# VectorE's rounds in a graph convolution written in another order, and the feed-forward's bias added by VectorE

## The chip, the core and the metric

The kernel runs on one core of a Trainium2 chip. The metric is the device time of one execution in microseconds (us); the profile is of one execution, taken by the hardware profiler. The engines are named as in the profile: PE (TensorE), DVE (VectorE), ACT (ScalarE), POOL (GpSimd) and SP (SyncE). Each has a queue of its own and the engines wait for each other on semaphores.

## The reference

The kernel computes a layer norm, a graph network of two convolutions with a residual, a second layer norm, and a feed-forward with a residual that counts for the rows with the larger routing weights alone. There are 6250 nodes of 256 numbers and 100000 edges, sorted by destination, all in 32 bit.

```python
def _gcn(x, W, b, src, dst, w, n):
    h = x @ W
    agg = jax.ops.segment_sum(w[:, None] * h[src], dst, num_segments=n)
    return agg + b
...
h = jax.nn.gelu(jnp.einsum('bkd,dh->bkh', sel, w1) + b1)
y = jnp.einsum('bkh,hd->bkd', h, w2) + b2
...
x = x + _L0_gnn_ref(_layernorm(x, axis=-1), edge_weight, L0_gnn_W1, L0_gnn_b1, L0_gnn_W2, L0_gnn_b2, L0_gnn_Wl, L0_gnn_bl, edge_index, batch0, L0_gnn_root_idx)
x = x + _L0_ffn_ref(_layernorm(x, axis=-1)[None], L0_ffn_attention_mask, L0_ffn_wr, L0_ffn_br, L0_ffn_w1, L0_ffn_b1, L0_ffn_w2, L0_ffn_b2)[0]
```

The change concerns the segment sums of both convolutions and the bias `b2` of the feed-forward.

## The kernel before, in words

**Windows, groups, rounds.** The nodes are cut into 49 windows of 128 (`NW`), each with a sum in `acc`. The edges are cut into tiles of 128; four tiles (`TG`) are a group and three groups (`QG`, numbered q0, q1 and q2) are a round. Each of the two layers runs 52 rounds (`NIT`), from the high nodes downward. A group goes through four engines. POOL issues four indirect gathers of 128 rows each (L466) into a ring of six groups, as soon as DVE has given back the slot (`group_used`, L1348). DVE builds the four one-hot matrices `S` of the group (`select`, L1254) two groups ahead (`select_ahead`). PE multiplies them with the gathered rows and sums the four products in one of the two banks of `ps_agg` (`sums`, L757; a row of the profile shows 8 records per sum). DVE adds the bank into the window's `acc` (`add_last`, L1262). Sum number i on PE waits for DVE's add call i, which frees the bank that it overwrites.

**Extra sums.** Where a group's edges belong to two windows, a second sum of the same rows is needed, with the one-hot matrices `S_more`. DVE shifts the destinations (`dmore`, L1358), builds `S_more` (L1254) and later adds once more. There are 46 of these in each layer (the profile's 92 times four selects).

**The matrix of the first 256 nodes.** In layer 0 the sources that lie in the first two windows are collected in a dense matrix. Four of its 160 tiles are built in each of rounds 1 to 40: DVE makes two one-hot matrices per tile (`hot_tiles`, L1302 and L1303, in q0), PE multiplies them (`build_tiles`, L790, behind q1's sum), and DVE adds the products at a place that it reads from a table (`add_tiles`, L1317, at the end of q2). In rounds 41 to 50 PE multiplies the finished matrix with blocks of rows (`dense_chunk`, L805), and DVE copies and adds (`copy_chunk`, L1323; `add_chunk`, L1330).

**Steps.** In 46 of the 52 rounds of a layer a finished window (number s of the step) is processed along the way. In layer 0 ACT copies it to `stage`, PE turns it (L888, q1) and multiplies it (`h_step0`, L912, in q2), ACT makes `yT`, DVE makes `zT` from it in q0 of the next round (`z_step0`), and DVE clears the slot in q2. In layer 1 DVE adds a dense block in q0 of each round (`add_block`, L1271), makes the residual and the statistics in q0 (`x1_step`, L1555 and after), the norm's factors in q1 (`norm_step`), and nothing in q2.

**The feed-forward** runs on PE in the same rounds, two windows in two rounds: in rounds of even s one down product in q1 and one in q2, in rounds of odd s one up product in each. A down product begins with a product of a single row, which puts the bias into all rows of `ps_dn` (L954, 2 records), then 16 records of L956. ACT copies `ps_dn` into `acc` (`keep_ffn`, L616), and the next down product waits for this copy (`down_kept`). After the last round a tail handles the windows that are left.

The order on each engine is the order in which the code is written; nothing reorders it. L numbers are those of the kernel before.

Of the kernel before, what the change touches and what calls it, by code (L numbers as in the profile page):

```python
# [17 lines left out]
def gnn_ffn_kernel(nc, x, src, dst, edge_weight, W1, b1, W2, b2, Wl, bl, root_idx,  # L18
# [3 lines left out]
    ds = bass.ds  # L22
# [75 lines left out]
    with ctx:  # L98
# [39 lines left out]
        fb2r = acc[0:1, 2, :]  # L138
# [202 lines left out]
        def _(sp):  # L341
# [30 lines left out]
            sp.wait_ge(build_added, NM + BPER + 1)  # L372
# [37 lines left out]
        def _(pool):  # L410
# [10 lines left out]
            for q in range(QG):  # L421
                part = slice(q * D // QG, (q + 1) * D // QG)
                pool.dma_start(fb2r[:, part], fb2[part].rearrange("(o n) -> o n", o=1)).then_inc(landed[1][q], 16)
# [60 lines left out]
        def _(act):  # L484
# [133 lines left out]
            def stage_step1(s):  # L618
# [9 lines left out]
                with act.Else():  # L628
                    nc.scalar.activation(xnT[:, :, P:2 * P], ps_h[:, 0:D].rearrange("p (k n) -> p k n", k=KC), ACT.Copy).then_inc(xnT_ready, 1)
                    keep_ffn(s)  # L630
# [9 lines left out]
            def norm_step1(s):  # L640
# [7 lines left out]
                with act.If((s & 1) < 1):  # L648
                    keep_ffn(s)
                with act.Else():  # L650
# [70 lines left out]
        def _(pe):  # L721
# [63 lines left out]
            def build_tiles(it):  # L785

                pe.wait_ge(build_added, it * BPER + 1)
# [47 lines left out]
            def edge_round(l, it, steps, s=None, matrix_work=True):  # L835
# [82 lines left out]
            for s, n in ((build_added, BPER + 1), (chunk_copied, B_IT), (dense_done, B_IT), (dense_added, B_IT + 2), (chunk_loaded[0], (B_IT - 1) * 8 + 1), (chunk_loaded[1], (B_IT - 1) * 8 + 1)):  # L918
# [32 lines left out]
            def down_part(window, c0, c1):  # L951

                if c0 == 0:
                    nc.tensor.matmul(ps_dn[:, 0:D], ones[0:1, :], fb2r, start=True, stop=False)  # L954
                for c in range(c0, c1):
                    last = nc.tensor.matmul(ps_dn[:, 0:D], hT[:, c, window * P:(window + 1) * P], fw2s[:, c, :], start=False, stop=(c == HC - 1))  # L956
# [3 lines left out]
            def down(window):  # L960
                down_part(window, 0, HC)
# [149 lines left out]
        def _(dve):  # L1111
# [186 lines left out]
            def hot_tiles(it):  # L1298

                for t in range(BPER):  # L1300
                    at = within(dve.snap(it * BPER + (t - BPER)), NM - 1)
                    V.tensor_scalar(src_hot[:, t, :], iota[:, 0:P], src_low[:, ds(at, 1)], None, ALU.is_equal)  # L1302
                    last = V.tensor_scalar(key_hot[:, t, :], iota[:, 0:KEYS], keys[:, ds(at, 1)], wc[:, ds(at, 1)], ALU.is_equal, ALU.mult)  # L1303
                last.then_inc(build_ready, 1)

            def add_tiles(it):

                dve.wait_ge(matrix_cleared, len(XCH))
                for t in range(BPER):
                    at = within(dve.snap(it * BPER + (t - BPER)), NM - 1)  # L1310
                    base = within(dve.value_load(base_row[0:1, ds(at, 1)]), MSPAN - SPAN)  # L1311
                    to = matrix[:, :, ds(base, SPAN)]
                    if t == 0:
                        dve.wait_ge(build_done, it)
                    dve.wait_ge(build_added, it * BPER + (t + 1))
                    of = up_banks[:, t // 2, t % 2 * KEYS:(t % 2 + 1) * KEYS].rearrange("p (r a) -> p a r", a=NW)
                    V.tensor_tensor(to, to, of, op=ALU.add).then_inc(build_added, 1)  # L1317

            def copy_chunk(it):

                a0 = within(dve.snap(it * -CHUNK + (NW + 1 - CHUNK + B_IT * CHUNK)), NW + 1 - CHUNK)
                dve.wait_ge(build_added, NM + BPER + 1)
                V.tensor_copy(chunk_a, xs[:, ds(a0, CHUNK), :]).then_inc(chunk_copied, 1)  # L1323

            def add_chunk(it, done):

                of = up_banks[:, ds(within(dve.snap((it + B_IT) & 1), 1), 1), :].rearrange("p b n -> p (b n)")
                dve.wait_ge(dense_done, it + 1)
# [3 lines left out]
            def edge_round(l, it, steps, matrix_work=True):  # L1332

                for q in range(QG):
# [9 lines left out]
                    else:  # L1344
                        if q == 0:
# [3 lines left out]
                    select_ahead(l, it, q)  # L1349
                    if l == 1 and q == 0:  # L1350
                        add_block(p0)
                    dve.reg_mov(pend, slot)
                    if steps and q == 0:
# [341 lines left out]
```

## Time and profile before

| | us |
|---|---|
| median of 3 runs | 2465.49 (2459.48 to 2467.07) |
| the profiled execution | 2472.53 |
| its span, first to last instruction | 2470.8 |
| PE busy | 1779.1 (72%) |
| DVE busy | 1190.3 (48%) |
| POOL busy | 1208.3 (49%) |
| ACT busy | 373.5 (15%) |

Layer 0's rounds lie between 76 and about 1131 us of the span, layer 1's between about 1190 and 2378; the stretch from 205 to 940 holds the rounds of layer 0 that both build the matrix and have steps, the stretch from 1310 to 2378 the rounds of layer 1 with steps. Busy time says how long an engine executed instructions; instructions that only set registers, branch, wait or issue a DMA are not in it, though an engine's queue needs time for them. A wait with the word issue as its releaser is time in which the engine waited for nothing that the profile shows. In a row of a timeline, the bracket at the end is the idle time ahead of the instruction and what ended it.

### The profile page before, as it was taken

To read this page: it belongs to the slowest core of one execution; us is meant where nothing else is said; L and a number is where in the kernel's file an instruction comes from. 1 tells how busy PE (TensorE), PEld (TensorE's weight loads), DVE (VectorE), ACT (ScalarE), POOL (GpSimd) and SP (SyncE) were. 2 spreads that over 40 slices of the span, in tenths; PEclk is the share of its full clock that TensorE was granted. 3 is DMA by queue.
4 is the path that set the end of the run, shared out by engine and by line. 5 is a ranking of instruction groups with operands and counts; after the bars stand their busy time and mean duration, and the time that the engine had idled before them with its cause. 6 is when DMAs were issued, how large, how long until landed. Compare 5 with 4: busy or idle time off the path is not lost.

```text
span 2470.8 us, 40077 instructions
## 1 busy us (share of the span) xinstructions
PE 1779.1 (72%) x7053; PEld 1399.0 (57%) x7054; DVE 1190.3 (48%) x4251; ACT 373.5 (15%) x930; POOL 1208.3 (49%) x1280
## 2 busy tenths in 40 slices
PE   1366676666767668778567887788787878878787
PEld 0255555555545546556345666666666666656675
DVE  6645545555444443333234445444444444454456
ACT  4400000000000000001001112111121121221231
POOL 4555555655555555562455454444445455554500
PEclk9877888888878889898779899988899999999997
DMA  7522222322222226335323222222222222222303
GB/s 213 158 72 75 76 82 77 89 79 87 80 82 81 82 86 214 117 117 173 115 80 89 72 83 79 81 72 72 68 79 81 72 86 81 83 83 81 89 1 104
DMA packets 120804, 227.96 MB, mean 92 GB/s; under 512 B 25944, under 2 KB 79640, under 8 KB 120126
## 3 DMA queue, kind: packets, MB, share of 16 engines
q0 software_dynamic: 59808, 163.13, 22.7%
q1 hardware_dynamic: 49548, 54.19, 6.9%
q10 hardware_dynamic: 11410, 10.26, 1.3%
q14 instruction: 30, 0.25, 0.0%
q8 instruction: 8, 0.13, 0.0%
HBM read 201.30 MB, written 26.19 MB: 92 GB/s over the span
## 4 chain that ended last, share of the span: by engine, by line
PE 37%; issue 22%; DVE 17%; DVEq 16%; another core or an unknown queue 6%; ACT 2%; DMA 1%; ACTq 0%; POOL 0%
PE ps_agg L757 17%; PE ps_dn L956 6%; PE ps_up L967 5%; DVE S L1254 4%; DVE S_more L1254 2%; DVEq L1254 2%; DVEq L1335 2%; DVEq L1311 2%; PE ps_agg L824 2%; DVEq L1356 2%; PE ps_dn L954 1%; PE ps_o L1000 1%; DVEq L1262 1%; DVE acc L1262 1%
## 5 line engine op out<-in xcount | busy, mean ns | idle before, releaser
L466 POOL DMA_INDIRECT ring<-conv_rows,idx x612 | 585.2, 956 | 585.8 <-DVEq L1348 415.3
L757 PE MATMUL ps_agg<-ring,S 128*128 (+1 forms) x2496 | 664.1, 415 | 238.6 <-DVE acc L1262 111.2
L466 POOL DMA_INDIRECT ring<-normed_rows,idx x600 | 576.3, 960 | 472.9 <-DVEq L1348 314.0
L757 PEld LDWEIGHTS ps_agg<-ring,S 128*128 128x128 f32 x2496 | 505.7, 208 | 352.2 <-issue 278.9
L757 PE MATMUL ps_agg<-ring,S_more 128*128 (+1 forms) x736 | 280.0, 547 | 334.3 <-DVE S_more L1254 225.0
L1262 DVE TENSOR_TENSOR acc<-acc,ps_agg x406 | 170.9, 421 | 724.9 <-PE ps_agg L757 296.5
L757 PEld LDWEIGHTS ps_agg<-ring,S_more 128*128 128x128 f32 x736 | 192.4, 274 | 408.9 <-issue 372.9
L1254 DVE TENSOR_SCALAR S<-iota,dstc,wc 128x128 f32<-128x128 int16 x1264 | 354.6, 366 | 24.8 <-issue 24.2
L956 PE MATMUL ps_dn<-fw2s,hT 128*128 128x256 f32 x848 | 220.2, 416 | 0.0
L967 PE MATMUL ps_up<-xnT,fw1s 128*128 128x256 f32 x800 | 189.1, 391 | 13.4 <-ACT hT L609 13.4
L956 PEld LDWEIGHTS ps_dn<-fw2s,hT 128*128 128x128 f32 x848 | 170.6, 207 | 44.3 <-issue 20.1
L967 PEld LDWEIGHTS ps_up<-xnT,fw1s 128*128 128x128 f32 x800 | 155.1, 197 | 38.0 <-ACT hT L609 16.4
L563 ACT ACTIVATE stage<-acc 128x256 f32 (+1 forms) x98 | 40.8, 416 | 558.3 <-DVEq L1355 528.9
L1254 DVE TENSOR_SCALAR S_more<-iota,dmore,wc 128x128 f32<-128x128 int16 x368 | 105.6, 356 | 22.3 <-issue 11.0
L1317 DVE TENSOR_TENSOR xs<-xs,ps_up 128x245 f32 x160 | 65.8, 411 | 104.1 <-issue 84.0
L1271 DVE TENSOR_TENSOR acc<-acc,ps_agg 128x512 f32<-128x512 f32 x52 | 35.7, 686 | 148.5 <-PE ps_agg L824 112.6
L573 ACT ACTIVATE xnT<-ps_t 128x256 f32<-128x256 f32 x49 | 18.8, 384 | 520.8 <-PE ps_t L888 320.3
L609 ACT ACTIVATE hT<-ps_up,fb1c 128x256 f32<-128x256 f32 (+1 forms) x212 | 81.9, 470 | 53.9 <-PE ps_up L967 35.8
L790 PE MATMUL ps_up<-hT 128*128 128x245 f32 x320 | 80.5, 397 | 2.5 <-DVE hT L1303 2.5
L912 PE MATMUL ps_h<-xnT,W1s 128*128 128x128 f32 x392 | 58.9, 299 | 26.7 <-ACT xnT L573 24.7
L790 PEld LDWEIGHTS ps_up<-hT 128*128 128x128 f32 x320 | 68.0, 214 | 14.6 <-issue 5.6
L912 PEld LDWEIGHTS ps_h<-xnT,W1s 128*128 128x128 f32 x392 | 57.7, 214 | 32.4 <-ACT xnT L573 27.1
(270 smaller groups left out, 1498.4 us busy)
## 6 DMA issues: line engine op xcount, KB each, us to landing
ring<-conv_rows,idx POOLq DMA_INDIRECT x612
ring<-normed_rows,idx POOLq DMA_INDIRECT x600
blocks<-first_matrix SPq DMA_DIRECT2D x52, 128.0 KB
blocks<-conv_rows SPq DMA_DIRECT2D x52, 128.0 KB
first_matrix<-xs SPq DMA_DIRECT2D x5, 1280.0 KB
conv_rows<-rows ACTq DMA_DIRECT2D x49, 128.0 KB
blocks<-normed_rows SPq DMA_DIRECT2D x9, 640.0 KB
xs<-in_x SPq DMA_DIRECT2D x6, 640.0 KB
```

The costliest lines, as they stand in the source:

```text
L466: pool.indirect_dma_start(out=ring[:, slot * TG + t, :], out_offset=None, in_=rows_of, in_offset=bass.IndirectOffsetOnAxis(ap=at, axis=0)) ...
L609: last = nc.scalar.activation(hT[:, b * HB + c, 0:tokens], ps_up[:, c, 0:tokens], ACT.Gelu_apprx_tanh, bias=fb1c[:, b * HB + c:b * HB + c ...
L757: last = nc.tensor.matmul(to, select[:, t, :], moving, start=(t == 0), stop=(t == TG - 1))
L790: last = nc.tensor.matmul(up_banks[:, t // 2, t % 2 * KEYS:(t % 2 + 1) * KEYS], src_hot[:, t, :], key_hot[:, t, :], start=True, stop=True)
L824: last = nc.tensor.matmul(to, block_a[:, m * P:(m + 1) * P], block_t, start=True, stop=True)
L912: last = nc.tensor.matmul(ps_h[:, c * P:(c + 1) * P], W1s[:, k, c * P:(c + 1) * P], aggT[:, k, :], start=(k == 0), stop=(k == KC - 1))
L956: last = nc.tensor.matmul(ps_dn[:, 0:D], hT[:, c, window * P:(window + 1) * P], fw2s[:, c, :], start=False, stop=(c == HC - 1))
L967: last = nc.tensor.matmul(ps_up[:, c, 0:tokens], fw1s[:, k, (b * HB + c) * P:(b * HB + c + 1) * P], of[:, k, :], start=(k == 0), stop=(k = ...
L1254: last = V.tensor_scalar(to[:, t, :], iota[:, 0:P], at, wc[:, ds(column, 1)], ALU.is_equal, ALU.mult)
L1262: V.tensor_tensor(to, to, flat(ps_agg[:, ds((i + 1) & 1, 1), 0:D]), op=ALU.add).then_inc(acc_step[l], 1)
L1311: base = within(dve.value_load(base_row[0:1, ds(at, 1)]), MSPAN - SPAN)
L1317: V.tensor_tensor(to, to, of, op=ALU.add).then_inc(build_added, 1)
```

## The change

1. In every group DVE builds `S_more`, where it is needed, right after `add_last`, and only then the `S` of two groups ahead; in layer 1 the dense block's add comes behind both.
2. The matrix tiles: two are handled in q0 and two in q1, each as two one-hot matrices followed by the add of the tile of the round before. PE builds behind q2's sum instead of q1's, ahead of `h_step0`. `add_chunk` goes from the end of q2 to q0 of the next round, `copy_chunk` to q1. The semaphores' start values follow.
3. The feed-forward's bias is copied to all 128 partitions once, by three DMAs of POOL's queue of the same number as before (128 rows each instead of one). In the rounds the down product starts without the one-row product, ACT's copy is left out, and DVE adds `ps_dn` and the bias into `acc` instead: behind `norm_step` in q1 in rounds of odd s, in q2 in rounds of even s. The tail keeps the one-row product and ACT's copy.

```diff
-                    nc.tensor.matmul(ps_dn[:, 0:D], ones[0:1, :], fb2r, start=True, stop=False)
...
+            def down_part(window, c0, c1, bias=True):
+
+                if c0 == 0 and bias:
+                    nc.tensor.matmul(ps_dn[:, 0:D], ones[0:1, :], fb2r, start=True, stop=False)
...
             def down(window):
-                down_part(window, 0, HC)
+                down_part(window, 0, HC, False)
...
-                pe.wait_ge(build_added, it * BPER + 1)
+                pe.wait_ge(build_added, it * BPER + (BPER + 1))
...
-                    if l == 0 and q == 1 and matrix_work:
+                    if l == 0 and q == QG - 1 and matrix_work:
                         first_nodes(it)
...
+            def matrix_tiles(it, q, adds):
+
+                pair = range(q * BPER // 2, (q + 1) * BPER // 2)
+                with dve.If(it < B_IT):
+                    now = within(dve.snap(it), B_IT - 1, 1)
+                    for t in pair:
+                        hot_tile(now, t)
+                        if adds:
+                            add_tile(now, t)
...
                     dve.sem_inc(group_used[l], 1)
+                    dve.reg_mov(pend, slot)
+                    if matrix == "adds" and q == 0:
+                        with dve.If(it > B_IT):
+                            add_chunk(it, p0 + 2)
+                    with dve.If(e0 < e1):
+
+                        V.tensor_scalar(dmore[:, :], dstc[:, ds(tile, TG)], float(P), None, ALU.add).then_inc(shifted[l], 1)
+                        dve.wait_ge(shifted[l], e0 + 1)
+                        select(more_ready[l], S_more[:, :, :], dmore, tile)
+
                     select_ahead(l, it, q)
                     if l == 1 and q == 0:
                         add_block(p0)
-                    dve.reg_mov(pend, slot)
...
                     if steps:
                         steps[q]()
+                    if matrix and q < 2:
+                        matrix_tiles(it, q, matrix == "adds")
...
+                with dve.If((s & 1) > 0):
+                    keep_ffn(s)
+
+            def keep_step(s):
+
+                with dve.If((s & 1) < 1):
+                    keep_ffn(s)
+
+            def keep_ffn(s):
+
+                slot = within(dve.snap(s * -1 + (NW - 1 + A0 + SKEW)), NACC - 1)
+                dve.wait_ge(down_done, s + 2)
+                V.tensor_tensor(flat(acc[:, ds(slot, 1), :]), ps_dn[:, 0:D], fb2b, op=ALU.add).then_inc(down_kept, 1)
```

**DVE, layer 0.** The adds of the matrix tiles, at the end of q2 before the change (the first two of the four that follow each other; `xs` holds the matrix, `base_row` is the table that says where a product is added):

```order
413 L1385 COMPARE_AND_BRANCH
414 L1311 ISA
415 L1311 TENSOR_LOAD base_row
416 L1315 REGISTER_ALU
417 L1317 ISA
418 L1317 TENSOR_TENSOR xs<-xs,ps_up 128x49x5
```

And after the change, in q0 of a round with a step, behind `zT` (the one-hot matrices lie in `hT`; the new lines L1300, L1301 and L1313 are the old L1302, L1303 and L1317):

```order
630 L1241 SCALAR_TENSOR_TENSOR zT<-yT 128x256
631 L1331 COMPARE_AND_BRANCH
632 L1300 ISA
633 L1300 TENSOR_SCALAR hT<-iota,routed 128x128
634 L1301 ISA
635 L1301 TENSOR_SCALAR hT<-iota,keys,wc 128x245
636 L1308 ISA
637 L1308 TENSOR_LOAD base_row
...
640 L1313 TENSOR_TENSOR xs<-xs,ps_up 128x49x5
```

Each load from the table now stands behind two one-hot instructions, and `zT` stands ahead of all matrix work, where before it came behind the one-hot matrices.

**PE, layer 0.** The build, between q1's and q2's sums before the change:

```order
226 L810 COMPARE_AND_BRANCH
227 L787 ISA
228 L790 MATMUL ps_up<-hT 128x245 x4
...
250 L888 MATMUL ps_t<-ident,stage 128x128 x2
251 L900 MATMUL ps_o<-rootrow,ones 128x256
252 L903 MATMUL ps_o<-W2s,zT 128x256 x2
...
280 L912 MATMUL ps_h<-xnT,W1s 128x128 x4
```

And after it, behind q2's sum (new L787 is the old L790, new L909 the old L912):

```order
256 L807 COMPARE_AND_BRANCH
257 L784 ISA
258 L787 MATMUL ps_up<-hT 128x245 x4
259 L807 UNCONDITIONAL_BRANCH
...
279 L905 REGISTER_ALU
280 L909 MATMUL ps_h<-xnT,W1s 128x128 x4
```

The product `ps_h`, from which ACT makes the `yT` that `zT` needs, moved behind the build.

**DVE, layer 1.** Q0 of a round with a step before the change, where `acc` 128x512 is the dense block's add:

```order
928 L1254 TENSOR_SCALAR S<-iota,dstc,wc 128x128
929 L1268 REGISTER_ALU
930 L1271 REGISTER_ALU
931 L1271 ISA
932 L1271 TENSOR_TENSOR acc<-acc,ps_agg 128x512
933 L1352 REGISTER_ALU
934 L1352 ISA
...
938 L1358 TENSOR_SCALAR dmore<-dstc 128x4
...
947 L1254 TENSOR_SCALAR S_more<-iota,dmore,wc 128x128
```

And after it (new L1251, L1268 and L1369 are the old L1254, L1271 and L1358):

```order
1074 L1369 TENSOR_SCALAR dmore<-dstc 128x4
...
1083 L1251 TENSOR_SCALAR S_more<-iota,dmore,wc 128x128
...
1092 L1251 TENSOR_SCALAR S<-iota,dstc,wc 128x128
1093 L1265 REGISTER_ALU
1094 L1268 REGISTER_ALU
1095 L1268 ISA
1096 L1268 TENSOR_TENSOR acc<-acc,ps_agg 128x512
```

`S_more` is now made before DVE waits for the dense block and the sum of the group.

## Rows read from the trace of the kernel before

**Rows 1.** The page's first part: busy time, share of the span, instructions.

```profile
span 2470.8 us, 40077 instructions
PE 1779.1 (72%) x7053; PEld 1399.0 (57%) x7054; DVE 1190.3 (48%) x4251; ACT 373.5 (15%) x930; POOL 1208.3 (49%) x1280
```

**Rows 2.** Stretches: length, then busy time by engine, granted clock, DMA.

```profile
205.00:940.00 735.00, 497.55 (x1955) 393.42 (x1956) 365.97 (x1220) 63.36 (x176) 403.25 (x422) 0.82 0.28 83
1310.00:2378.00 1068.00, 865.33 (x3522) 686.27 (x3522) 509.21 (x1936) 209.37 (x554) 511.56 (x536) 0.92 0.26 77
```

**Rows 3.** Waits of DVE, 205 to 940: total, times, longest.

```profile
DVE acc L1262 <- issue: 87.8, 61, 5.9
DVE xs L1317 <- issue: 77.6, 88, 3.0
```

**Rows 4.** Waits of DVE, 1310 to 2378.

```profile
DVE acc L1262 <- PE ps_agg L757: 138.8, 71, 6.8
DVE acc L1262 <- issue: 120.1, 73, 5.2
DVE acc L1271 <- PE ps_agg L824: 111.1, 30, 5.3
```

**Rows 5.** Waits of PE, 205 to 940.

```profile
PE ps_agg L757 <- DVE S_more L1254: 91.9, 15, 8.4
```

**Rows 6.** Waits of PE, 1310 to 2378.

```profile
PE ps_agg L757 <- DVE S_more L1254: 118.0, 35, 6.6
...
PE ps_dn L954 <- ACT acc L616: 1.0, 1, 1.0
```

**Rows 7.** Groups by line: busy, mean ns, idle before and its releasers.

```profile
L757 PE MATMUL ps_agg<-ring,S 128*128 x2472 | 656.7, 414 | 185.3 <-DVE acc L1262 111.2 <-issue 57.3 <-ACT ring L532 13.1
L757 PE MATMUL ps_agg<-ring,S_more 128*128 x728 | 278.0, 548 | 332.0 <-DVE S_more L1254 225.0 <-issue 82.1 <-DVE acc L1262 24.9
L1262 DVE TENSOR_TENSOR acc<-acc,ps_agg x406 | 170.9, 421 | 724.9 <-PE ps_agg L757 296.5 <-issue 274.0 <-remote 123.2
L1303 DVE TENSOR_SCALAR hT<-iota,keys,wc 128x245 f32<-128x245 int16 x160 | 68.5, 428 | 0.0
L1317 DVE TENSOR_TENSOR xs<-xs,ps_up 128x245 f32 x160 | 65.8, 411 | 104.1 <-issue 84.0 <-DVE xs L1317 13.5 <-PE ps_up L790 4.4
L466 POOL DMA_INDIRECT ring<-normed_rows,idx x600 | 576.3, 960 | 472.9 <-DVEq L1348 314.0 <-issue 156.1 <-remote 2.8
```

**Rows 8.** Timeline, 776 to 789: a stop of DVE and POOL's gathers.

```profile
776.69 0.95 POOL L466 DMA_INDIRECT ring<-normed_rows,idx  x1 [3.95 <-DVEq L1348]
...
785.55 0.94 POOL L466 DMA_INDIRECT ring<-normed_rows,idx  x1 [0.30 <-issue]
...
788.29 0.42 DVE L1262 TENSOR_TENSOR acc<-acc,ps_agg  x1 [5.86 <-issue]
```

**Rows 9.** Timeline, the same round: PE's build and `ps_h`.

```profile
780.68 1.84 PE L790 MATMUL ps_up<-hT 128*128 128x245 f32 x8
...
785.98 1.05 PE L912 MATMUL ps_h<-xnT,W1s 128*128 128x128 f32 x8
```

**Rows 10.** Timeline, layer 1, q0 of a round with an extra sum.

```profile
1802.56 0.69 DVE L1271 TENSOR_TENSOR acc<-acc,ps_agg 128x512 f32<-128x512 f32 x1 [5.22 <-PE ps_agg L824]
...
1804.14 1.12 DVE L1254 TENSOR_SCALAR S_more<-iota,dmore,wc 128x128 f32<-128x128 int16 x4
...
1805.71 3.78 PE L757 MATMUL ps_agg<-ring,S_more 128*128 x8 [3.04 <-DVE S_more L1254]
```

**Rows 11.** Timeline, layer 1, q2 of a round of even s.

```profile
2307.76 0.42 DVE L1262 TENSOR_TENSOR acc<-acc,ps_agg  x1 [0.89 <-issue]
...
2308.10 1.11 DVE L1254 TENSOR_SCALAR S<-iota,dstc,wc 128x128 f32<-128x128 int16 x4
...
2308.72 0.69 PE L954 MATMUL ps_dn<-acc,ones 1*128 1x256 f32 x2
...
2309.34 3.72 PE L956 MATMUL ps_dn<-fw2s,hT 128*128 128x256 f32 x16
```

More of the change, by code:

```diff
@@ L1296, in _, with hot_tile @@
             MATRIX_LINKS = 2
[L1298 to L1317, printed above, removed]
+            def hot_tile(it, t):
+                at = within(dve.snap(it * BPER + (t - BPER)), NM - 1)
+                if t == 0:
+                    dve.wait_ge(build_done, it)
+                V.tensor_scalar(src_hot[:, t, :], iota[:, 0:P], src_low[:, ds(at, 1)], None, ALU.is_equal)
+                last = V.tensor_scalar(key_hot[:, t, :], iota[:, 0:KEYS], keys[:, ds(at, 1)], wc[:, ds(at, 1)], ALU.is_equal, ALU.mult)
+                if t == BPER - 1:
+                    last.then_inc(build_ready, 1)
@@ new lines, in add_tile @@
+            def add_tile(it, t):
+                at = within(dve.snap(it * BPER + (t - 2 * BPER)), NM - 1)
+                base = within(dve.value_load(base_row[0:1, ds(at, 1)]), MSPAN - SPAN)
+                to = matrix[:, :, ds(base, SPAN)]
+                of = up_banks[:, t // 2, t % 2 * KEYS:(t % 2 + 1) * KEYS].rearrange("p (r a) -> p a r", a=NW)
+                dve.wait_ge(build_done, it)
+                dve.wait_ge(build_added, it * BPER + (t + 1))
+                V.tensor_tensor(to, to, of, op=ALU.add).then_inc(build_added, 1)
@@ L1329, in add_chunk @@
+                dve.wait_ge(dense_done, it)
                 dve.wait_ge(acc_step[0], done)
                 V.tensor_tensor(first_acc, first_acc, of, op=ALU.add).then_inc(dense_added, 1)
[L1332 removed]
+            def matrix_tiles(it, q, adds):
[6 more added lines that the diff above has]
+                            add_tile(now, t)
+                if adds:
+                    with dve.Else():
+                        with dve.If(it < B_IT + 1):
+                            for t in pair:
+                                add_tile(within(dve.snap(it), B_IT, B_IT), t)
+                        if q == 1:
+                            with dve.If(it < M_IT):
+                                copy_chunk(within(dve.snap(it), M_IT - 1, B_IT))
@@ L1428, in rounds @@
                     with dve.Fori(0, 1) as it:
-                        edge_round(l, it, None, False)
+                        edge_round(l, it, None)
                     row_factors(1, [row_sums(1, q) for q in range(2, QG)][-1])
                     matrix_tables()
-                with dve.Fori(1 - l, d) as it:
-                    edge_round(l, it, None)
+                    dve.wait_ge(matrix_cleared, len(XCH))
+                    with dve.Fori(1, 2) as it:
+                        edge_round(l, it, None, "hot")
+                matrix = None if l else "adds"
+                with dve.Fori(2 - 2 * l, d) as it:
+                    edge_round(l, it, None, matrix)
                 ahead_of_steps()
```

57 lines of the change are left out of this document (22 added, 35 removed).

## The prediction

> **What bounds the kernel now.** I read the page's busy times first, then the stretches, then what DVE and PE wait for in the two long stretches, and last single rounds of the timeline. PE is busy for 1779.1 us of 2470.8 [rows 1], so no engine is full over the whole span, and the two layers have different limits. From 205 to 940, 35 rounds of layer 0, PE is busy for 497.55 of 735 us and DVE for 365.97 [rows 2]. Half of DVE's time is left, but it is not free: DVE's own queue needs it. In front of the edge adds DVE waits 87.8 us, and in front of the matrix adds 77.6 us, for nothing that the profile shows [rows 3]; these are register, branch and table-load instructions between the operations. I take layer 0 to be bound by DVE's instruction stream, whose group sections follow each other with little true waiting. From 1310 to 2378, 46 rounds of layer 1, PE is busy for 865.33 of 1068 us at a granted clock of 0.92 [rows 2], and DVE waits for PE, 138.8 us for edge sums and 111.1 us for the dense block [rows 4]; there PE is the bound. What holds PE back there is DVE's `S_more`: 118.0 us in 35 waits [rows 6].
>
> One thing disturbs both. From 776.69 to 786.5 POOL issues eight gathers back to back, the second four straight behind the first, and in their second half DVE stops for 5.86 us ahead of an add with no releaser [rows 8]. Nearly all such stops of the trace lie within POOL's bursts, where the sections of two groups follow each other by less than the 5.0 us (four gathers of 0.96 us [rows 7] and 0.30 us between) that POOL needs for one group.
>
> **The change part by part.** The sum is made against the profiled execution's 2472.5 us, which lies 7 us above the median of 2465.5.
>
> Matrix tiles, layer 0. Before, 160 adds of 411 ns stand alone, with 104.1 us of idle time ahead of them, 84.0 of it issue [rows 7], which is 0.53 us per add for the load from the table and what follows it. Now each load stands behind two one-hot instructions, the longer of which takes 428 ns [rows 7]. The one-hot instructions of L1303 have no idle time ahead of them [rows 7], so register work is done while the operation ahead runs, and the load may be, too. The gain is at most the 84 us, and at least nothing, if the load waits for the operations ahead of it. The 160 adds are in the rounds that DVE bounds; against them stand the second branch in q1 and a wait more per tile. I take -50.
>
> `S_more` first, layer 0. PE waits 91.9 us for `S_more` between 205 and 940 [rows 5]. Before, four selects of `S` stand ahead; they take 1.11 us [rows 11]. They hid register work of the extra branch, though, which now stands bare, so I count about 0.65 us for each of the 46 extras: -30, between nothing and -92. DVE itself waits for the extra sum in the same group, so it gains with PE.
>
> PE's build behind q2, layer 0. The build takes 1.84 us and `ps_h` 1.05 us behind it, both at the full clock [rows 9]; before, the build lay ahead of q2's sum. ACT's `yT` and then DVE's `zT` wait for `ps_h`, and `zT` now stands ahead of the matrix tiles. What covers the build is DVE's q2 and the first part of the next q0: an add (0.42), four selects (1.11) [rows 11], twice, with their register work, some 4 to 5 us. At the full clock 1.84 + 1.05 and ACT's part fit; at half the clock 5.8 us do not, by 1 to 2 us. In 46 rounds that is 0 to +70; most rounds fit, so I take +15. If the cover were gone, all 2.89 us in 46 rounds would cost 133 us.
>
> DVE's stops. They were up to 87.8 us of issue ahead of the adds in layer 0 and 120.1 in layer 1 [rows 3, 4]. The sections of layer 0 become more even (long, long and short instead of long, short and long), but none gets longer than POOL's 5.0 us by much. From -80 to +60; I take 0.
>
> That makes layer 0 -65.
>
> One-row product, layer 1. From 2308.72 to 2309.34, 0.62 us of PE pass until the first of the 16 records of the down product starts [rows 11]. There are 48 in the loop: 30 us on the engine that is the bound. Some of them lie in time in which PE waits anyway; -25, between 0 and -30.
>
> `S_more` ahead of the dense block, layer 1. DVE waits 5.22 us for PE and then adds the block at 1802.56; `S_more` starts at 1804.14, takes 1.12 us, and PE has stood idle for 3.04 us when the sum starts [rows 10]. After the change `S_more` is built within those 5.22 us, and PE goes on without a pause. Twelve rounds of the stretch have this, with pauses of 1.8 to 5.4 us and 28 us in all: -28. The other 23 waits of the 118.0 us [rows 6] hold the remaining 90 us, and in them `S_more` comes about 0.7 us earlier: -16. Together between -10 and -118.
>
> Granted clock. An extra sum's record takes 548 ns, one of a plain sum 414 [rows 7], and the one behind the pause of 3.04 us takes 3.78 us for eight [rows 10]: half the clock, after idle time. If all 728 records ran as the plain ones do, 98 us would be gained; most pauses shrink rather than vanish, so I take -18, most of it in layer 1. The Trainium skill (TensorE: Matmul & The Clock Gate, Part 1: The HAM clock gate) has the same direction: the throttled state is the default, and activity lifts it.
>
> The copy on DVE, layer 1. An operation of this kind takes 421 ns [rows 7], 48 times: 20 us of DVE, which is busy for 509.21 of 1068 us [rows 2]; in itself it costs little where DVE waits for PE. The Trainium skill (Perfetto Trace Analysis, Optimizing Scalar/DVE Operations) advises to move work from DVE to the scalar engine when DVE is saturated, and this change goes the other way; by that rule the 20 us would be added, while the stretch's rows show DVE about half busy. The wait is what matters. Before, PE waited 1.0 us in the whole stretch for ACT's copy [rows 6]. Now in rounds of even s the second down product waits until DVE has added in q2, behind its edge add and the selects. In the round shown the add starts at 2307.76, the selects end at 2309.21, and with a branch and 0.42 us the copy would end at about 2310.1, where PE was ready at 2308.72 [rows 11], or earlier without the one-row product. That is 1.4 to 2 us in a round without an extra sum, less where an extra sum keeps PE busy: about 0.9 us in the mean over 23 rounds, +21. If DVE stops there, 2 to 3 us more in those rounds: up to +60. Behind the waiting product on PE stands the next round's dense block, for which DVE waits. In rounds of odd s the down product is long done.
>
> Layer 1: -25 -28 -16 -18 +21 is -66; in rounds of odd s the copy puts q2's `group_used` some 0.6 us later and so POOL's bursts apart, -4 for stops that this avoids: -70. Both layers: -135. 2472.5 - 135 = 2337.5; less 7 for the median, **2330**.
>
> **The rivals.**
> - *Layer 0 gives nothing.* POOL needs 3 x 5.0 us per round and a round takes 735 / 35 = 21.0. If DVE gets faster, the groups follow closer, POOL's gathers run together for longer, and the stops eat what was saved. For it: POOL already issues bursts of eight [rows 8]. Against it: the limit of 15 us is 6 us away. 2465.5 - 70 = 2395.
> - *Layer 1 gives nothing.* DVE's copy comes 3 us late in each even round (23 x 3 = 69) and uses up the 70. For it: the one late round above; against it: DVE has waits of 138.8 us for PE there [rows 4], so it is usually early. 2465.5 - 65 = 2400.
> - *More than forecast.* The stops fall with the evener sections and PE's clock stays up: the 87.8 us of rows 3 halved and 45 of the 98 us of the clock: -90 more, 2240.
> - *Slower.* `zT` becomes the wait of layer 0: DVE stands in q0 for `yT`, with the matrix tiles and the next edge adds queued behind it, and PE, which then idles, falls to the lower clock and is later still. Without the +15, the rest is -150; it decides from 150 / 46 = 3.3 us per round on. At 4 us the time is 2465.5 - 150 + 184 = 2500. Build and `ps_h` at half the clock give 5.8 us against a cover of 4 to 5, so 3.3 would need a stop on top.
> - *The rounds don't speed up at all*, because what is saved on one engine only moves into waits for gathers: 2465. I see little for it, since PE's and DVE's waits name each other, not DMAs.
>
> **How the numbers follow.** The forecast (2270 to 2390 by its own bounds) has 0.55; layer 0 without a gain 0.16; layer 1 without one 0.08; more than forecast 0.10; slower 0.08; no change 0.03. A range from 2235 to 2440 leaves out the slower case, the no-change case and part of the gains beyond. The bound of "the same" is 0.3%, 7 us, since the runs lie within 0.3% of each other. All of the first four cases are faster, but for 0.01 that falls within the bound and 0.01 beyond it: faster 0.87, same 0.04, slower 0.09.
>
> **What would show it.** In the profile of after: the matrix adds with an issue wait well below 84 us; DVE's waits for `yT` ahead of `zT` near zero (if they are over 100 us, the slower rival); in layer 1 no wait of DVE's `S_more` behind the dense block's add, and PE's 118.0 us near 70; only ten records of the one-row product; a new wait of PE's down product on DVE's copy of about 20 us; rounds of about 19.2 us in layer 0 and 21.7 in layer 1 instead of 21.0 and 23.2. I would be wrong if DVE's stops grew, or if the load from the table can't run beside the one-hot instructions.

## The result: slower by 2.6%

The changed kernel takes 2527.82 us in the median of 10 runs (2521.62 to 2542.4), the kernel before 2463.46 (10 runs): a ratio of 1.0257, 95% interval 1.0223 to 1.0291. The forecast was 2330, in a range that ended at 2440.

The page's first part after the change, against [rows 1]:

```profile
span 2525.1 us, 40087 instructions
PE 1788.6 (71%) x6957; PEld 1409.2 (56%) x6958; DVE 1222.3 (48%) x4299; ACT 359.0 (14%) x882; POOL 1202.3 (48%) x1280
```

The two stretches of [rows 2], at their new places:

```profile
210.00:950.00 740.00, 517.39 (x1952) 394.53 (x1951) 372.15 (x1235) 61.17 (x173) 403.22 (x422) 0.82 0.28 81
1338.00:2430.00 1092.00, 846.42 (x3401) 689.64 (x3402) 533.05 (x1971) 192.83 (x500) 507.43 (x535) 0.87 0.26 75
```

PE has 19 us less to do in layer 1's stretch, and the stretch is 24 us longer, at a granted clock of 0.87 instead of 0.92. The groups that answer to [rows 7] show that the work did move as written:

```profile
L754 PE MATMUL ps_agg<-ring,S 128*128 x2472 | 717.5, 441 | 238.6 <-DVE acc L1259 124.5 <-issue 75.5 <-DVE acc L1268 19.3
L754 PE MATMUL ps_agg<-ring,S_more 128*128 x728 | 261.0, 521 | 227.1 <-DVE S_more L1251 171.6 <-DVE acc L1268 32.0 <-issue 23.3
...
L1313 DVE TENSOR_TENSOR xs<-xs,ps_up 128x245 f32 x160 | 65.2, 407 | 11.5 <-issue 7.4 <-DVE xs L1313 0.4
...
L1251 DVE TENSOR_SCALAR S<-iota,dstc,wc 128x128 f32<-128x128 int16 x1264 | 360.0, 364 | 149.5 <-issue 148.4
...
L951 PE MATMUL ps_dn<-acc,ones 1*128 1x256 f32 x10 | 4.0, 480 | 0.6 <-ACT acc L616 0.6
```

The matrix adds now have 7.4 us of issue ahead of them instead of 84.0, and ten one-row records are left. But `S`, which had 24.8 us of idle time ahead of it in the trace before, has 149.5. This is its row before:

```profile
L1254 DVE TENSOR_SCALAR S<-iota,dstc,wc 128x128 f32<-128x128 int16 x1264 | 354.6, 366 | 24.8 <-issue 24.2
```

What waits in layer 1 is seen in DVE's waits from 1338 to 2430, which answer to [rows 4] (remote is a release that the profile could not place):

```profile
DVE acc L1268 <- remote: 181.0, 27, 7.1
DVE acc L1259 <- issue: 113.6, 102, 1.7
DVE acc L1268 <- PE ps_agg L754: 77.4, 16, 6.5
```

and in PE's, which answer to [rows 6]:

```profile
PE ps_t L885 <- ACT stage L563: 137.1, 33, 6.1
PE ps_agg L754 <- DVE S_more L1251: 34.7, 26, 3.6
...
PE ps_dn L953 <- DVE acc L1604: 4.9, 7, 0.9
```

`S_more` costs PE 34.7 us instead of 118.0, as meant, and the copy on DVE only 4.9. But the wait for `stage` was 8.0 us before, in the stretch from 1310 to 2378:

```profile
PE ps_t L888 <- ACT stage L563: 8.0, 6, 2.7
```

Now it is 137.1: PE wants to turn the finished window, and ACT has not staged it, since DVE has not added the dense block. One round's timeline shows why:

```profile
2323.15 0.42 DVE L1259 TENSOR_TENSOR acc<-acc,ps_agg  x1 [1.11 <-issue]
...
2325.81 1.03 PE L821 MATMUL ps_agg<-blocks 128*128 128x256 f32 x4
...
2328.86 0.95 POOL L466 DMA_INDIRECT ring<-conv_rows,idx  x1 [0.30 <-issue]
2332.07 0.69 DVE L1268 TENSOR_TENSOR acc<-acc,ps_agg 128x512 f32<-128x512 f32 x1 [7.00 <-remote]
2332.96 0.42 ACT L563 ACTIVATE stage<-acc 128x256 f32 x1 [10.24 <-DVEq L1380]
2333.43 0.69 PE L885 MATMUL ps_t<-ident,stage 128*128 128x128 f32 x2 [4.86 <-ACT stage L563]
...
2334.62 3.77 PE L754 MATMUL ps_agg<-ring,S 128*128 x8 [0.50 <-issue]
```

PE's dense product, all that the add needs, ends at 2326.84. DVE's wait ends at 2331.75 (the record of its queue's own wait at L1267, which the rows leave out), 1.9 us after the last of eight gathers that POOL has issued back to back since 2320.11. PE stands idle for 4.86 us meanwhile, and its next sum takes 3.77 us, where the one ahead of the pause, at 2326.68, took 1.89: the granted clock is 1.00 ahead of the pause and 0.50 from 2334.60 to 2338.40.

In the last 44 rounds of layer 1 the delay from the end of the dense product to DVE's answer is 3.9 us in the mean (172 us), and in 43 of them the answer comes 1.1 to 2.1 us after a burst's end; before, it is 0.7 us (31 us). Not all of these 141 us is lost, as PE waits 83 us less for `S_more` and has 19 us less to do.

These are the stops of [rows 8], but at a new place. Before, q1's section was so short that q2's gathers followed q1's by 0.76 us, DVE stopped behind q2, ahead of the first add of q0, while PE had its down product and the dense product to do, and POOL's next burst began apart (this is POOL in the round of [rows 11]):

```profile
2308.07 0.94 POOL L466 DMA_INDIRECT ring<-conv_rows,idx  x1 [0.76 <-issue]
...
2314.74 0.94 POOL L466 DMA_INDIRECT ring<-conv_rows,idx  x1 [1.98 <-DVEq L1348]
```

Now q1's section is 6.2 us instead of 5.5 where it has no extra sum, and in the same place of a round the gap is wide:

```profile
2343.26 0.94 POOL L466 DMA_INDIRECT ring<-conv_rows,idx  x1 [1.50 <-DVEq L1362]
```

So DVE runs through q2 without a stop, gives back q0's slot 3.2 us after q2's (6.7 before, by the two rows above), and the gathers of q2 and q0 join in one burst of eight, which lies over the dense add. Layer 1 has 47 bursts of eight (with gaps under 0.5 us), before 7.

A second loss shows in layer 0, in the first add of round 1:

```profile
115.84 0.42 DVE L1259 TENSOR_TENSOR acc<-acc,ps_agg  x1 [17.07 <-ACT xs L545]
```

The wait for the cleared matrix was moved from the first matrix add to ahead of round 1: from its first add to that of round 1, round 0 takes 33.7 us instead of 17.5.

A third loss lies in rounds 41 to 50 of layer 0, in which the finished matrix is multiplied. DVE's wait ahead of the moved `add_chunk` (new L1326, old L1330) was the second of these two lines and is now the first (950 to 1165 after, 940 to 1131 before):

```profile
DVE acc L1326 <- remote: 55.1, 7, 11.1
DVE acc L1330 <- remote: 9.5, 4, 4.3
```

Counted from first add to first add, the spans' difference of 54 us comes together like this: 12 us in rounds 0 and 1 of layer 0, nothing in rounds 2 to 40 (818.0 us, before 818.5), 15 in rounds 41 to 50 (208.7, before 193.3) and 27 in the rounds of layer 1.

### The profile page after: what moved, and what is told of

Its sections match the earlier page's. It is cut to its first block, busy times and chain, and to the rows that moved or that the text cites. A ratio compares the mean times of both kernels' runs of the same rounds, so it can differ in the third digit from the quotient of the medians.

```text
span 2525.1 us, 40087 instructions
## 1 busy us (share of the span) xinstructions
PE 1788.6 (71%) x6957; PEld 1409.2 (56%) x6958; DVE 1222.3 (48%) x4299; ACT 359.0 (14%) x882; POOL 1202.3 (48%) x1280
## 3 DMA queue, kind: packets, MB, share of 16 engines
q0 software_dynamic: 59808, 163.26, 22.4%
## 4 chain that ended last, share of the span: by engine, by line
PE 17%; DVE 14%; issue 12%; DVEq 10%; another core or an unknown queue 9%; ACT 1%; DMA 0%; ACTq 0%
PE ps_agg L754 8%; PE ps_dn L953 4%; DVE S L1251 3%; PE ps_up L964 2%; DVEq L1349 2%; DVE acc L1268 1%; DVEq L1251 1%; DVEq L1367 1%; DVE S_more L1251 1%; DVE bst L1573 1%; DVEq L1259 1%; DVE rows L1572 1%; DVE rows L1241 1%; DVE rows L1570 1%
## 5 line engine op out<-in xcount | busy, mean ns | idle before, releaser
L754 PE MATMUL ps_agg<-ring,S 128*128 (+1 forms) x2496 | 724.9, 441 | 291.8 <-DVE acc L1259 124.5
L754 PEld LDWEIGHTS ps_agg<-ring,S 128*128 128x128 f32 x2496 | 535.1, 221 | 431.9 <-issue 348.5
L1251 DVE TENSOR_SCALAR S<-iota,dstc,wc 128x128 f32<-128x128 int16 x1264 | 360.0, 364 | 149.5 <-issue 148.4
L754 PE MATMUL ps_agg<-ring,S_more 128*128 (+1 forms) x736 | 264.6, 522 | 228.4 <-DVE S_more L1251 172.9
L754 PEld LDWEIGHTS ps_agg<-ring,S_more 128*128 128x128 f32 x736 | 184.7, 262 | 300.2 <-issue 266.6
L953 PE MATMUL ps_dn<-fw2s,hT 128*128 128x256 f32 x848 | 208.6, 400 | 7.0 <-DVE acc L1604 4.9
L1268 DVE TENSOR_TENSOR acc<-acc,ps_agg 128x512 f32<-128x512 f32 x52 | 35.8, 688 | 268.6 <-remote 181.0
L885 PE MATMUL ps_t<-ident,stage 128*128 128x128 f32 x196 | 52.1, 358 | 150.0 <-ACT stage L563 146.4
L885 PEld LDWEIGHTS ps_t<-ident,stage 128*128 128x128 f32 x196 | 31.4, 182 | 178.7 <-ACT stage L563 163.3
L1251 DVE TENSOR_SCALAR S_more<-iota,dmore,wc 128x128 f32<-128x128 int16 x368 | 105.6, 357 | 15.0 <-issue 4.5
L589 ACT ACTIVATE yT<-ps_h,b1c 128x128 f32<-128x128 f32 x98 | 30.7, 364 | 451.4 <-remote 293.1
L1241 DVE SCALAR_TENSOR_TENSOR zT<-yT 128x256 f32<-128x256 f32 x99 | 42.1, 425 | 78.7 <-ACT yT L589 67.7
L787 PE MATMUL ps_up<-hT 128*128 128x245 f32 x320 | 78.0, 388 | 1.7 <-DVE xs L1313 1.7
L644 ACT ACTIVATE xn<-rows,norm 128x256 f32<-128x256 f32 x48 | 28.8, 600 | 304.0 <-DVE norm L1585 234.3
```

Of the source, the lines that this page charges most:

```text
L754: last = nc.tensor.matmul(to, select[:, t, :], moving, start=(t == 0), stop=(t == TG - 1))
L787: last = nc.tensor.matmul(up_banks[:, t // 2, t % 2 * KEYS:(t % 2 + 1) * KEYS], src_hot[:, t, :], key_hot[:, t, :], start=True, stop=True)
L885: last = nc.tensor.transpose(ps_t[:, k * P:(k + 1) * P], stage[:, k * P:(k + 1) * P], ident[:, :])
L1241: return V.scalar_tensor_tensor(to, of, SLOPE, of, ALU.mult, ALU.max)
L1251: last = V.tensor_scalar(to[:, t, :], iota[:, 0:P], at, wc[:, ds(column, 1)], ALU.is_equal, ALU.mult)
L1268: V.tensor_tensor(first_acc, first_acc, flat(ps_agg[:, ds((i + 1) & 1, 1), :]), op=ALU.add).then_inc(acc_step[1], 1)
```

## The experiments

Ratios are to the runs of the kernel before on the same chip; "delay" is the sum over 44 rounds of layer 1 described above.

| kernel | median us | ratio, 95% interval | delay us |
|---|---|---|---|
| before | | 1 | 31 |
| changed | 2527.82 | 1.0257, 1.0223 to 1.0291 | 172 |
| e1_used_late | 2428.18 | 0.9882, 0.9827 to 0.9937 | 8 |
| e2_order_only | 2477.38 | 1.0094, 1.0061 to 1.0127 | 138 |
| e3_bias_only | 2494.33 | 1.0166, 1.0112 to 1.0219 | 116 |
| e4_cleared_late | 2485.56 | 1.0108, 1.0047 to 1.0169 | 167 |
| e5_both_late | 2422.62 | 0.9890, 0.9858 to 0.9922 | 4 |
| e6_gathers_apart | 2198.60 | 0.8967, 0.8924 to 0.9010 | 9 |
| e7_order_both_late | 2406.14 | 0.9835, 0.9781 to 0.9888 | 6 |
| e8_before_used_late | 2513.40 | 1.0254, 1.0202 to 1.0306 | 2 |
| f1_before_apart | 2286.14 | 0.9273, 0.9216 to 0.9331 | 9 |
| f2_after_apart_cleared_late | 2196.42 | 0.8906, 0.8849 to 0.8964 | 16 |
| f3_order_only_apart | 2218.31 | 0.8995, 0.8937 to 0.9053 | 12 |
| f4_bias_only_apart | 2261.77 | 0.9170, 0.9110 to 0.9230 | 13 |
| g1_gap_half | 2498.30 | 1.0109, 1.0044 to 1.0175 | 151 |
| g2_gap_one_and_half | 2266.87 | 0.9187, 0.9135 to 0.9239 | 12 |
| g3_half_rows | 2523.45 | 1.0215, 1.0159 to 1.0271 | 178 |
| g4_gap_inside | 2368.42 | 0.9560, 0.9488 to 0.9632 | 48 |

**e1_used_late**: the slot of q0 is given back behind the dense add.

```diff
-                    dve.sem_inc(group_used[l], 1)
+                    if l == 0 or q:
+                        dve.sem_inc(group_used[l], 1)
...
                         add_block(p0)
+                        dve.sem_inc(group_used[l], 1)
```

> The changed kernel with one edit: in layer 1 DVE gives back the ring slot of q0 (group_used) only behind the dense block's add, so that POOL's gathers for q0 no longer run straight behind those for q2. Theory A (DVE stops while POOL's gathers run back to back, and in the changed kernel the burst of eight lies over DVE's wait for the dense block, ending 1.9 to 2.0 us before DVE goes on, while PE waits for stage): the dense add follows PE's dense product within 0.2 us in most rounds of layer 1, PE's 137 us of waits for stage fall below 50, the rounds fall from 23.7 to about 21, and the time to 2420 (2380 to 2470). Theory B (the time is lost to DVE's longer instruction stream, the branches around the copy with the bias): the same 2528, or slower, since the gathers start later.

The ratio falls from 1.0257 to 0.9882, some 92 us. POOL's burst before the dense add is now q2's alone, DVE answers soon after the product, and q0's gathers begin behind it:

```profile
1815.40 0.95 POOL L466 DMA_INDIRECT ring<-conv_rows,idx  x1 [0.30 <-issue]
...
1815.55 1.03 PE L821 MATMUL ps_agg<-blocks 128*128 128x256 f32 x4
1817.68 0.69 DVE L1268 TENSOR_TENSOR acc<-acc,ps_agg 128x512 f32<-128x512 f32 x1 [1.25 <-PE ps_agg L821]
1817.99 0.94 POOL L466 DMA_INDIRECT ring<-conv_rows,idx  x1 [1.64 <-DVEq L1377]
```

The delay falls from 172 to 8 us, and PE's wait for `stage` in the whole run to 24.0. The bursts of eight are still there (44); only their place has changed. Theory A holds, B falls. In the traces 82 us of the gain lie in rounds 6 to 50 of layer 1 (1077.5 to 995.9 us). Another 16 lie in rounds 2 to 40 of layer 0 (818.0 to 802.4), where the edit changes nothing; what shortened those is open.

**e2_order_only and e3_bias_only**: one part of the change each; the diffs are the change's own lines, taken out or put into the kernel before.

```diff
-                down_part(window, 0, HC, False)
+                down_part(window, 0, HC)
...
-            rounds(1, (x1_step, norm_step, keep_step), NW - 1, last_norm, lambda: dve.wait_ge(x_again, 16 * (len(XCH) + len(PART))))
+            rounds(1, (x1_step, norm_step, no_step), NW - 1, last_norm, lambda: dve.wait_ge(x_again, 16 * (len(XCH) + len(PART))))
```

> The reordering alone: the bias stays with PE's one-row product and ACT's copy. Theory A: the burst of eight stands before the dense block here too, so the time stays near the changed kernel's, 2500 to 2560. Theory B (the copy on DVE is what costs): back to 2465 or below, 2380 to 2470.

> The bias part alone on the kernel before: no one-row product, no ACT copy, DVE adds the bias in q1 of odd and q2 of even rounds. Theory A: the order of q0 is as before, so no large loss; 2440 to 2480. Theory B: 2500 or more.

Each part alone is slower than the kernel before, by 0.9% and 1.7%. That this adds up to 2.6% may be chance, as the delays, 138 and 116 us, do not add up to 172. For the reordering alone A had 2500 to 2560 and B at most 2470, and 2477 is neither. For the bias part I had expected no large loss by A, and that was a miss: B's number came out, but not by B's mechanism. It lengthens q1 too, layer 1 then has 31 bursts of eight and a delay of 116 us, and PE waits in the whole run as in the changed kernel:

```profile
PE ps_t L885 <- ACT stage L563: 107.4, 30, 6.2
```

**e4_cleared_late and e5_both_late**: the wait for the cleared matrix behind round 1; in e5 with e1's edit.

```diff
-                    dve.wait_ge(matrix_cleared, len(XCH))
                     with dve.Fori(1, 2) as it:
                         edge_round(l, it, None, "hot")
+                    dve.wait_ge(matrix_cleared, len(XCH))
```

> The changed kernel with DVE's wait for the cleared matrix (matrix_cleared) moved from ahead of round 1 to behind it, as no matrix add stands in round 1. In the changed kernel's trace DVE waits there 17.07 us for ACT's clearing, and round 0 of layer 0 takes 34.7 us instead of 18.5. If that wait is on the path: 10 to 17 us less, 2511 to 2518. If the wait only moves to round 2: 2525 to 2531.

> The changed kernel with q0's group_used behind the dense add in layer 1 and the wait for the cleared matrix behind round 1. If the two costs are separate, they add: the 2428 of the first edit alone less 10 to 17 for the cleared matrix, 2405 to 2425 (0.980 to 0.988 of the kernel before). If the wait for the cleared matrix is hidden once layer 1 is faster: the same as the first edit alone, 0.988.

Round 0 falls to 17.7 us. The ratio falls by 1.5%, more than the 17 us of the wait explain and more than either expectation had. In the traces 15 us are gone from rounds 0 and 1 and 18 from rounds 2 to 40, which are as short in e1 and e2, without this edit. On top of e1 it moves nothing that can be told (0.989 and 0.988). So the 17 us are seen in the trace, and what they are worth in the end stays unclear.

**e7_order_both_late and e8_before_used_late**: e5 without the bias part, and e1's edit on the kernel before.

```diff
-                    dve.sem_inc(group_used[l], 1)
+                    if l == 0 or q:
+                        dve.sem_inc(group_used[l], 1)
...
                         add_block(p0)
+                        dve.sem_inc(group_used[l], 1)
```

> The kernel of the two late edits without the bias part, so with PE's one-row product and ACT's copy. If the bias part is worth what the one-row product takes on PE (0.62 us in 47 rounds, less new waits): 10 to 30 us slower than with it, 2425 to 2450. If the bias part costs by itself, whatever the bursts do (as the bias alone on the kernel before was 1.7% slower): faster than with it, 2380 to 2405.

> The kernel before with q0's group_used of layer 1 behind the dense add and nothing else. Theory A: the kernel before has 7 bursts of eight in layer 1 and a dense delay over 1 us in 17 rounds, so there is little to win: 2430 to 2470. If giving the slot back later is a gain whatever the order: some 100 us less, 2350 to 2380.

Without the bias part e5's kernel is not slower (intervals overlap), so with bursts about, leaving out the one-row product is worth nothing that can be told. e8 is a miss for both expectations: the kernel before gets 2.5% slower. The delay at the dense add is 2 us there, but the bursts of eight rise from 7 to 37. In its rounds of layer 1 (1316 to 2400) PE waits 49.9 us for DVE's edge adds, before 18.9. So a late `group_used` is no gain by itself; that the moved bursts make these waits is argued and not shown.

**e6_gathers_apart**: the changed kernel, with four small memsets on POOL behind each group's gathers.

```diff
+        pad = sb("pad", [P, 96])
...
+                    for _ in range(4):
+                        link(nc.gpsimd.memset(pad[:, :], 0.0))
```

> The changed kernel with four small memsets on POOL behind each group's four gathers, so that two groups' gathers never run back to back (some 1.2 us between them). No DVE instruction moves. Theory A (a burst of more than four gathers stops DVE): the dense add follows PE's dense product within 1.3 us in nearly all rounds of layer 1, and the time falls below 2470, perhaps to 2430. Theory C (DVE is late at the dense add because of the order of its own instructions, and the burst is a bystander): the dense delay stays at 3.9 us and the time at 2528 or above, as POOL has more to do.

This is 13% faster than the changed kernel and 10.3% faster than the kernel before, far more than A expected, although POOL has more to do and no instruction of DVE moved. Of the gain over the changed kernel the traces show 162 us in rounds 6 to 50 of layer 1 and 102 in rounds 2 to 40 of layer 0. The gap between q2's and q0's gathers is now 1.6 us in the round shown, and DVE's dense add follows PE within half a microsecond:

```profile
1716.55 0.95 POOL L467 DMA_INDIRECT ring<-conv_rows,idx  x1 [0.30 <-issue]
1717.50 1.08 POOL L470 MEMSET pad<- 128x96 f32 x4
1719.10 0.95 POOL L467 DMA_INDIRECT ring<-conv_rows,idx  x1 [0.52 <-POOL pad L470]
...
1719.62 1.03 PE L824 MATMUL ps_agg<-blocks 128*128 128x256 f32 x4
...
1721.01 0.69 DVE L1271 TENSOR_TENSOR acc<-acc,ps_agg 128x512 f32<-128x512 f32 x1 [2.29 <-PE ps_agg L824]
```

**f1 to f4**: the same memsets in the kernel before, in e4, in e2 and in e3.

```diff
+                    for _ in range(4):
+                        link(nc.gpsimd.memset(pad[:, :], 0.0))
```

> The kernel before with the four memsets behind each group's gathers, nothing else. With the bursts gone from both kernels, the difference to the changed kernel with gathers apart (2199) is what the change is worth by itself. Theory A with the prediction's sum (order and bias save 135 us where no stop of DVE interferes): 2300 to 2340. Rival (all of the change's effect is where the bursts fall, its parts are worth nothing by themselves): 2185 to 2215.

> The changed kernel with gathers apart and the wait for the cleared matrix behind round 1. If that wait is on the path as before: 10 to 17 us less than 2199, 2180 to 2190. If the rounds behind catch up: 2195 to 2203.

> The reordering alone (bias by PE and ACT), gathers apart. If the prediction's bias terms hold (one-row product -25, copy's wait +21): within 15 us of 2199, 2185 to 2215. If the one-row product counts in full where PE is the bound, 2215 to 2235. If the bias part costs without bursts too, below 2185.

> The bias part alone on the kernel before, gathers apart. If the parts add up: the kernel before with gathers apart less what the bias part is worth in the other pair (f3 against 2199). If the copy on DVE is in the way of the late S_more of the old order: slower than the kernel before with gathers apart by 10 us or more.

With the gathers apart the change is a gain: from 2286 the reordering takes 68 us, the bias part 24, and both 90 with the late wait (f2, on the same chip). Without the late wait both take 75, by e6's ratio. The rival that all of it is where bursts fall is out, but so are the 135 us of the sum, with which f1 would have taken 2300 to 2340. The parts do not simply add up: on top of the reordering the bias part gives nothing that can be told (0.8995 in f3, 0.8967 in e6, the intervals overlap). In rounds 6 to 50 of layer 1 the traces show 79 us less for the reordering, 26 for the bias part and 82 for both; a round there falls from 22.5 to 20.7 us.

What the reordering is worth in layer 0 these runs can't say, as POOL bounds its rounds 2 to 40 in all of them: they take 717.8 us in f1, 716.4 in f3 and 713.5 in f2. POOL's wait for slots in these rounds, in the kernel before (120 to 938) and in f1 (109 to 827), is

```profile
POOL ring L466 <- DVEq L1348: 251.7, 77, 8.2
POOL ring L467 <- DVEq L1351: 12.3, 9, 1.9
```

and there is none in f2 and f3.

**g1 to g4**: what in a burst stops DVE. g1 and g2 have two and six memsets instead of four, g4 one behind each gather, all on e4's kernel; g3 is the changed kernel without memsets and with half of each gathered row left out.

```diff
-                    for _ in range(4):
+                    for _ in range(2):
...
-                        pool.indirect_dma_start(out=ring[:, slot * TG + t, :], out_offset=None, in_=rows_of,
+                        half = D if g < RAWG else D // 2
+                        pool.indirect_dma_start(out=ring[:, slot * TG + t, 0:half], out_offset=None, in_=rows_of if g < RAWG else rows_of.rearrange("n (h d) -> (n h) d", h=2),
```

> The changed kernel with the late wait for the cleared matrix, and two memsets behind each group's gathers instead of four (some 0.6 us between groups instead of 1.2). If DVE only needs any gap between groups: 2170 to 2200, as POOL has less to do. If the gap must be over about 1 us, as in the trace of the kernel before, where no stop is seen behind a gap of 1.1 us: the stops come back in part, 2230 to 2450.

> The same with six memsets (some 1.8 us between groups). If four already end the stops: 2196 to 2230, since POOL's floor per round rises from about 18.6 to 20.4 us and layer 0's rounds are at 18.4. If stops were left with four: 2150 to 2190.

> The changed kernel with gathers of rows of 128 numbers instead of 256, from the first half of the table read as rows of half the length (half of each gathered row is left out; the rest of the work is the same), no memsets. If the bytes that the gathers move stop DVE: the stops vanish, as with gathers apart, 2180 to 2250. If it is POOL's issuing, which takes the same 1.25 us per gather: 2490 to 2540, as the changed kernel.

> The changed kernel with the late wait for the cleared matrix, and one memset behind each single gather instead of four behind each group: the same added work on POOL, but no long gap. If the rate of gathers decides (1.25 us per gather is too fast, 1.55 is not): 2190 to 2230. If DVE needs one gap of about 1 us between groups: stops as in the changed kernel or worse, 2450 to 2560.

Two memsets are no help at all against e4's 1.0108; the stops had been expected back in part, and all are back. Six leave layer 1 as four do (a delay of 12 us, in f2 16), but cost more than the 2196 to 2230 of the expectation: a round of layer 0 then takes 19.9 us instead of 18.4, as POOL bounds it. The gap of g1 in a row of POOL's timeline is 1.0 us from the end of a gather to the next one:

```profile
1812.89 0.99 POOL L467 DMA_INDIRECT ring<-conv_rows,idx  x1 [0.30 <-issue]
1813.88 0.46 POOL L470 MEMSET pad<- 128x96 f32 x2
1814.88 0.95 POOL L467 DMA_INDIRECT ring<-conv_rows,idx  x1 [0.55 <-issue]
```

Half the bytes change nothing. PE's wait for `stage`, 146.4 us in the whole run of the changed kernel, is in g3

```profile
PE ps_t L886 <- ACT stage L564: 152.6, 40, 6.1
```

So it is not the bytes; the packets of the gathers' queue fell as well, from 59808 to 40608. What is left is POOL's issuing itself, or something that goes with it in the packets that remain. The same four memsets spread between the gathers (g4) give less than half of the gain: the rate counts a little, the gap much more.

## Why the prediction was wrong

The step that failed first is "DVE's stops ... From -80 to +60; I take 0". With the gathers apart the change is worth -75 to -90 us (e6 and f2 against f1), without that it costs 64, so the stops' place is a term of about +140 to +150 us, more than twice the upper bound. I had seen the stops and where they lie, and costed them only as a sum of issue time in DVE. What counts is what waits for DVE when it stops. Before, PE had work in most of those moments; after, it waited for the dense add. The sum of layer 1 says that the copy in q1 "puts q2's `group_used` some 0.6 us later and so POOL's bursts apart, -4". That had the mechanism and drew the wrong sign from it: the burst that was parted from q1's joined q0's.

A premise failed with it: "I take layer 0 to be bound by DVE's instruction stream". f1 leaves that stream as it was, and rounds 2 to 40 of layer 0 fall from 818.5 to 717.8 us, to POOL's pace. What bounded them was the stops and not the stream.

Step by step:

- *Matrix tiles, -50*: the load did run beside the one-hot instructions; issue ahead of the adds fell from 84.0 to 7.4 us. The time did not follow: rounds 2 to 40 take 818.0 us, before 818.5. In e1, e2, e4, e5 and e7, whose code for these rounds is the same, they take 793 to 802, so what the reordering gives there lies between nothing and 25 us and hangs on more than its order. The register work of the branch that came to stand between the add and `S` is bare in every group, not only in the 46 with an extra sum, as I had counted: 125 us more idle time ahead of `S` in the run, and in the stretch of [rows 3]:

```profile
DVE acc L1259 <- issue: 146.1, 89, 5.1
DVE S L1251 <- issue: 62.6, 95, 2.6
...
DVE zT L1241 <- ACT yT L589: 45.2, 7, 7.1
```

- *`S_more` first, layer 0, -30*: wrong. What answers to [rows 5] is more, not less:

```profile
PE ps_agg L754 <- DVE S_more L1251: 116.5, 25, 7.6
```

- *PE's build behind q2, +15*: a wait of 45.2 us for `yT` did come, in seven places. The slower rival named this wait, but needed over 3.3 us in each of 46 rounds; the slower result came by another way.
- *Layer 0, -65*: 27 us more in the traces. With gathers apart POOL's pace hides what the term is worth.
- *Waits that I did not cost*: the one for the cleared matrix, 17 us at round 1, and the one ahead of `add_chunk`, 55.1 us instead of 9.5 in rounds 41 to 50, which are 15 us longer. With gathers apart these rounds take 193 us (f2) against 191 (f1), so this too goes with the bursts.
- *One-row product -25 and the copy's wait +21*: the wait was 4.9 us, so the second term was too large. The first is not settled: with gathers apart the bias part gives 24 us alone (f1 to f4) and nothing that can be told on top of the reordering.
- *`S_more` ahead of the dense block, -28 and -16*: PE's waits for it fell by 83 us, more than that, and came back as the wait for `stage`.
- *Granted clock, -18*: it fell from 0.92 to 0.87 in layer 1, as PE's idle time moved into longer pauses. With gathers apart it rises there, from 0.91 (f1, 1163 to 2174) to 0.95 (f2, 1162 to 2093), and PE is busy for 778 us instead of 849. Where PE stands idle for 4.86 us, the next sum takes 3.77 us instead of 1.89. The direction that the Trainium skill (TensorE: Matmul & The Clock Gate, Part 1: The HAM clock gate) gives holds in these rows.
- *Layer 1, -70*: with gathers apart a round is 1.8 us shorter, 46 of them 83 us. By parts it is 79 of 82 us for the reordering, for which the sum had 62 with the clock, and 3 for the bias part on top of it, for which it had 8. That part of the sum was about right, under a condition that the kernel does not meet.

## What to carry to other kernels

Before work is taken off an engine, look at where its stops and waits fall, not only at their sum: a stop is free while its partner has work, and any change of section lengths moves it. Where POOL issues gathers group behind group, a gap made on purpose is worth a try; here four memsets were worth 7% on the kernel before, and with them the changed kernel is 10% faster than the kernel before instead of 2.6% slower. And a branch that is moved ahead of an instruction can take its register work into the open in every group, and not only in those that need it, as it did here ahead of `S`.

## What the runs showed of the hardware

DVE's queue stops while POOL issues indirect gathers of 128 rows every 1.25 us, from some 5 to 6 us after the first of eight until 1.1 to 2.1 us after the last. In the stop of [rows 8] the queue's own instructions, which the rows leave out, come some 0.7 us apart from 782.5 to 788.2. In the round of layer 1 shown above, the dense product ends at 2326.84 and DVE's wait for it 4.9 us later. A gap of 0.76 or 1.0 us between groups of four does not end this, a gap of 1.2 to 1.6 us does. It is not the loading of code, as far as the trace shows that: the changed kernel's run has 39 packets of instructions, three of them between 1390 and 2390, where DVE stops some forty times.

Half the bytes per row make no difference (1.0215 against 1.0257). That agrees with what the Trainium skill (SBUF — State Buffer, Who interferes with whom) says, that a transfer itself never contends with a compute engine. The same section of the Trainium skill says that DVE and GpSimd share a pair of ports, which one can hold against the other. Whether that pair is what stops DVE here, where it waits for a semaphore and executes nothing, is not shown by any run.
